# Attention and ternary feed-forward block: twenty down slabs summed earlier, five work orders changed, 24 down slabs kept on chip

**Trace summary.** How to read it: one execution, slowest core, us unless ns; L and a number is a source line. 1 busy time by engine, 2 the same in 40 slices (tenths; PEclk the granted TensorE clock), 3 DMA queues, 4 the chain that set the end, 5 groups by cost and what they waited for, 6 DMA issues and landing times.

```text
span 2671.4 us, 35001 instructions; the slowest of 8 cores (2632.3 to 2671.4 us)
## 1 busy us (share of the span) xinstructions
PE 2145.6 (80%) x12452; PEld 1086.9 (41%) x12452; DVE 1378.0 (52%) x1369; ACT 1367.7 (51%) x1365; POOL 58.3 (2%) x109
## 2 busy tenths in 40 slices
PE   3447765999897989897978888888882699999995
PEld 2333333556543434343433333333331455555542
DVE  5753332656534656555547777777761434333320
ACT  4555455889756766665655555555551322222210
POOL 0000000000000000000000000000000000100110
PEclk9667997999998999898989999999995899999997
DMA  6685749766568999999989999999977523333221
GB/s 191 189 260 182 189 140 224 254 235 243 200 207 301 292 296 291 273 279 282 276 227 275 274 277 278 276 277 276 277 222 250 192 87 111 111 104 110 80 63 41
DMA packets 154906, 574.99 MB, mean 215 GB/s; under 512 B 12016, under 2 KB 77680, under 8 KB 100208
## 3 DMA queue, kind: packets, MB, share of 16 engines
q1 hardware_dynamic: 145760, 529.74, 64.8%
q0 software_dynamic: 8976, 43.00, 7.2%
HBM read 523.41 MB, written 67.11 MB: 221 GB/s over the span
## 4 chain that ended last, share of the span: by engine, by line
PE 41%; DMA 18%; DVE 17%; ACT 10%; issue 9%; SPq 3%; DVEq 1%; ACTq 0%; POOL 0%; POOLq 0%
PE pd L432 17%; DMA wraw<-WuT 5%; DMA wdraw<-WdT 5%; DVE wt L834 5%; DVE wd8s L877 5%; PE qp L432 4%; PE pwo L432 4%; PE psS L432 4%; PE pav L432 3%; DMA wraw<-WgT 3%; ACT wsg L1052 3%; DMA z1r<-z_scr 3%; SPq L341 3%; ACT wdsg L1093 2%; PE pzw L432 2%
## 5 line engine op out<-in xcount | busy, mean ns | idle before, releaser
L432 PE MATMUL pu<-iaT,wt 128*128 128x512 bf16 x2048 | 481.3, 396 | 0.0
L432 PE MATMUL pg<-iaT,wt 128*128 128x512 bf16 x2048 | 454.7, 380 | 19.1 <-DVE wt L834 15.3
L432 PE MATMUL pd<-wd,y2T 128*128 128x512 fp8e4 x2048 | 458.1, 381 | 13.4 <-ACT sil L1108 13.1
L834 DVE SCALAR_TENSOR_TENSOR wt<-wraw,thrB,wsg 128x2048 fp8e4<-128x2048 f32 x128 | 296.5, 2349 | 68.5 <-ACT wsg L1052 68.4
L432 PEld LDWEIGHTS pu<-iaT,wt 128*128 128x128 fp8e4 x2048 | 208.6, 102 | 267.4 <-issue 46.1
L432 PEld LDWEIGHTS pg<-iaT,wt 128*128 128x128 fp8e4 x2048 | 200.3, 98 | 264.0 <-issue 26.2
L432 PEld LDWEIGHTS pd<-wd,y2T 128*128 128x128 bf16 x2048 | 198.6, 98 | 247.8 <-issue 24.2
L1024 ACT ACTIVATE attnU<-psS,ksc 128x1024 bf16<-128x1024 f32 x256 | 261.8, 1113 | 58.4 <-PE psS L432 57.6
L1052 ACT ACTIVATE wsg<-wraw,thrB 128x2048 bf16<-128x2048 f32 x128 | 250.8, 1994 | 32.4 <-DMA wraw<-WuT 15.2
L1112 ACT COPY y2T<-pt 128x1024 bf16<-128x1024 bf16 x64 | 64.7, 1011 | 313.8 <-PE pt L617 313.8
L910 DVE TENSOR_REDUCE zmx<-z 128x1 f32<-128x1024 f32 x64 | 78.1, 1220 | 274.7 <-ACT z L1120 274.7
(11 more groups left out here) (128 smaller groups left out, 2110.1 us busy)
## 6 DMA issues: line engine op xcount, KB each, us to landing
wraw<-WgT SPq DMA_DIRECT2D x128, 1024.0 KB, 14.4
wraw<-WuT SPq DMA_DIRECT2D x128, 1024.0 KB, 11.6
wdraw<-WdT SPq DMA_DIRECT2D x128, 1024.0 KB, 12.0
z_scr<-z1st SPq DMA_DIRECT2D x64, 512.0 KB, 12.5
z1r<-z_scr SPq DMA_DIRECT2D x64, 512.0 KB, 3.8
wd_scr<-wd8s SPq DMA_DIRECT2D x64, 256.0 KB, 5.3
wd<-wd_scr SPq DMA_DIRECT2D x8, 2048.0 KB, 26.7
xt<-x_own SPq DMA_DIRECT2D x8, 1024.0 KB, 7.9
```

Of the source, the lines that this page charges most:

```text
L432: return tensor.matmul(out, w, x, start=start, stop=stop, skip_group_check=skip)
L834: vector.scalar_tensor_tensor(wt[:, oc % 2, mi, :, :], wraw[:, sl, :], thrB[:, mi:mi + 1], wsg[:, mi, :], ALU.is_gt, ALU.min, saturate=Fal ...
```

**Timings so far.**

| stage | us from the start | length us | DMA GB/s |
|---|---|---|---|
| layer norm, keys, values | 0 to 231 | 231 | 215 |
| queries | 231 to 392 | 161 | 157 |
| attention, first part | 392 to 470 | 78 | 227 |
| attention, rest | 470 to 727 | 257 | 239 |
| output projection | 727 to 851 | 124 | 229 |
| gate and up, down sums | 851 to 1393 | 542 | 283 |
| gate and up, down ternary | 1393 to 2005 | 612 | 265 |
| down, start | 2005 to 2110 | 105 | 261 |
| down, token blocks | 2110 to 2671 | 561 | 88 |

**Computes.**

```python
x = layernorm(x)                                # per token, 2048 wide, 4 x 2048 tokens
# attention: 16 query heads, one key/value head of 128
q, k, v = heads(layernorm(x) @ Wq), *split(layernorm(x) @ Wkv)
q, k = l2norm(q) * 4, l2norm(k) * 4
s = layernorm(softmax(q @ k.T) @ v @ Wout)
# feed-forward, ternary weights: wq = clip(round(w / mean|w|), -1, 1) * mean|w|
def act_quant(t): return clip(round(t * 128 / max|t|), -128, 127) * max|t| / 128   # per token
gate = act_quant(x) @ ternary(w_gate).T         # 2048 -> 8192
up   = act_quant(x) @ ternary(w_up).T
mid  = silu(gate) * up
down = act_quant(hadamard_8192(mid)) @ ternary(w_down).T    # 8192 -> 2048
out  = x_in + s * silu(down)
```

**Modification.** The down slabs join the list of sums: 20 of the 64 are summed in front stages (32, 28, 64 and 24 slabs now), 44 in blocks 0 to 25 of the gate and up stage. In the query stage half of the slabs are summed on VectorE. The four slabs summed last are those that the gate and up stage needs first, so they are not loaded again. The output weights are loaded at heads 2, 5, 8 and 11 and no longer all together after the queries. In attention the products with the values are issued later and in groups, and the eviction of queries goes ahead of the square. The 64 ternary down slabs are made in blocks 27 to 61, one on VectorE before and one after the product of gate and up; ScalarE takes their signs ahead of the silu. Of them 24 stay on chip and are neither stored nor loaded back. The down stage makes one token block ready, starts its product, and interleaves the second and third block with it.

```diff
-SL_A, SL_B, SL_C, SL_D = 24, 20, 64, 20
+SL_A, SL_B, SL_C, SL_D = 32, 28, 64, 24
+N1 = SL_A + SL_B + SL_C + SL_D
+KD = N1 - NSL
+ND = 64 - KD
+OT = 26
+VALUES_AT = ((), (), (0,), (1,), (2,), (3,), (4, 5), (6,), (7,), (8,), (9,), (10, 11), (12,), (13,), (14,), (15,))
 NW, NG, QG = 8, 8, 8
+NRES = 24
+GRES = NRES // 8
...
+        wd8k = sbt_top("wd8k", [128, NRES, D], F8)
...
-            if oc < 30:
-                return range(64 * oc // 30, 64 * (oc + 1) // 30)
-            return range(64 + 2 * (oc - 31), 64 + 2 * (oc - 30)) if 31 <= oc < 63 else range(0)
+            if oc < OT:
+                return range(ND * oc // OT, ND * (oc + 1) // OT)
+            return range(ND + 64 * (oc - OT - 1) // (62 - OT), ND + 64 * (oc - OT) // (62 - OT)) if OT < oc < 63 else range(0)
...
-            return range(k0 + SL_D * t // 7, k0 + SL_D * (t + 1) // 7) if t < 7 else range(0)
+            return range(k0 + 6 + 3 * t, k0 + 9 + 3 * t) if 0 <= t < 6 else range(k0, k0 + 6) if t < 0 else range(0)
+
+        def slab_of(k):
+            if k >= N1 - 4:
+                return (0, 1, 64, 65)[k % 4]
+            return k + 2 if k < 62 else k + 4
+
+        def on_act(k):
+            return k < SL_A or k >= SL_A + SL_B + SL_C or (k < SL_A + SL_B and k % 2 == 0)
+
+        act_count = list(itertools.accumulate(int(on_act(k)) for k in range(N1)))
+        dve_count = [k + 1 - n for k, n in enumerate(act_count)]
...
-                sync.dma_start(out=wraw[:, k % 4, :], in_=(WgT, WuT)[k // 64][k % 64]).then_inc(ld_ring[k % 4], 16)
+                sync.dma_start(out=wraw[:, k % 4, :], in_=(WgT, WuT, WdT)[slab_of(k) // 64][slab_of(k) % 64]).then_inc(ld_ring[k % 4], 16)
...
+            for k in slabs_d(-1):
+                ldslab(k + 3)
             for t in range(TT):
                 for k in slabs_d(t):
-                    if k + 3 < NSL:
+                    if k + 3 < N1:
...
-                    if k >= 64:
-                        j = k - 64
-                        sync.wait_ge(wd_q, j + 1)
-                        sync.dma_start(out=wd_scr[:, j, :], in_=wd8s[:, j % 2, :]).then_inc(st_wd[j % 2], 16)
-                    if k + 2 < 128:
+                    if k >= ND:
+                        j = k - ND
+                        if j >= NRES:
+                            sync.wait_ge(wd_q, j + 1)
+                            sync.dma_start(out=wd_scr[:, j, :], in_=wd8s[:, j % 2, :]).then_inc(st_wd[j % 2], 16)
+                    if k + 2 < ND + 64:
...
-                if 2 <= m < 2 + NG:
-                    g = m - 2
-                    sync.dma_start(out=wd8[:, g * QG:(g + 1) * QG, :], in_=wd_scr[:, g * QG:(g + 1) * QG, :]
-                                   ).then_inc(ld_wd8[g], 16)
+                if NG - 1 <= m < 2 * NG - 1 - GRES:
+                    g = m - NG + 1 + GRES
+                    sync.dma_start(out=wd8[:, (g - GRES) * QG:(g - GRES + 1) * QG, :],
...
+            gpsimd.wait_ge(q_mm, 32)
+            gpsimd.wait_ge(q_trev, 32)
+            gpsimd.dma_start(out=goB[:], in_=g_outB).then_inc(ld_go, 16)
             for g in range(4):
-                gpsimd.wait_ge(q_mm, 32)
+                gpsimd.wait_ge(s_exp, TA * (3 * g + 2))
                 gpsimd.dma_start(out=wout[:, g * 4:(g + 1) * 4, :], in_=WoutG[g]).then_inc(ld_wo[g], 16)
...
-                values(n)
-                if n % TA == 3 and n >= TA:
+                if n % TA == 4 and n >= TA:
                     o_transp(n // TA - 1)
+                for kc in VALUES_AT[n % TA]:
+                    values(n - n % TA + kc)
             o_transp(H - 1)
...
+            for g in range(NG):
+                second(0, g)
+            transp(0, 0)
+            transp(0, 1)
+            for g in range(NG):
+                down(0, g)
+                if g < 3:
+                    transp(0, 2 * g + 2)
+                    transp(0, 2 * g + 3)
+                if g < 4:
+                    second(1, 2 * g)
+                    second(1, 2 * g + 1)
+                else:
+                    transp(1, 2 * g - 8)
+                    transp(1, 2 * g - 7)
+                    second(2, 2 * g - 8)
+                    second(2, 2 * g - 7)
+            for w in range(1, NW):
                 for g in range(NG):
-                    if w >= 0:
-                        down(w, g)
-                    if 0 <= w + 1 < NW:
+                    down(w, g)
+                    if w + 1 < NW:
                         transp(w + 1, g)
                     if w + 2 < NW:
...
+                for k in slabs_b(u):
+                    if not on_act(k):
+                        slab_sum(k)
...
+            def ternary_down(items):
+                for k in items:
+                    if k >= ND:
+                        j = k - ND
+                        vector.wait_ge(wd_sgn, j + 1)
+                        if j >= NRES + 2:
+                            vector.wait_ge(st_wd[j % 2], 16 * ((j - NRES) // 2))
+                        vector.scalar_tensor_tensor(wd8k[:, j, :] if j < NRES else wd8s[:, j % 2, :], wdraw[:, k % 3, :], thrB[:, 2:3],
+                                                    wdsg[:, j % 2, :], ALU.is_gt, ALU.min, saturate=False
+                                                    ).then_inc(wd_q, 1)
...
+                ternary_down(wd_items(oc)[:1])
+                if oc:
+                    z_low(oc - 1)
                 vector.wait_ge(u_mm, oc + 1)
                 vector.wait_ge(g_silu, oc + 1)
                 if oc:
                     vector.wait_ge(y_lo, oc)
                 vector.tensor_mul(yv[:], pu[:, :], sg[:, b, :]).then_inc(y_rdy, 1)
+                ternary_down(wd_items(oc)[1:])
...
+                if u >= 3:
+                    q_evict(u - 3)
                 scalar.wait_ge(q_mm, u + 1)
                 if u >= 2:
                     scalar.wait_ge(q_ss, u - 1)
                 scalar.activation(qsq[:, p, :], qp[u % 3][:, :], AF.Square).then_inc(q_sq, 1)
-                if u >= 3:
-                    q_evict(u - 3)
                 scalar.wait_ge(q_ss, u + 1)
...
+                for k in wd_items(oc):
+                    scalar.wait_ge(ld_wd[k % 3], 16 * (k // 3 + 1))
+                    if k < ND:
+                        if k:
+                            scalar.wait_ge(wd_abs, k)
+                        scalar.activation(wdsg[:, 0, :], wdraw[:, k % 3, :], AF.Abs, accum_out=wdabs[:, KD + k:KD + k + 1]
+                                          ).then_inc(wd_abs, 1)
+                    else:
+                        j = k - ND
+                        if j == 0:
+                            scalar.wait_ge(wd_thr, 1)
+                            scalar.wait_ge(wd_abs, ND)
+                        if j >= 2:
+                            scalar.wait_ge(wd_q, j - 1)
+                        scalar.activation(wdsg[:, j % 2, :], wdraw[:, k % 3, :], AF.Sign, bias=thrB[:, 2:3]
+                                          ).then_inc(wd_sgn, 1)
                 scalar.wait_ge(g_ev, oc + 1)
                 if oc >= 2:
                     scalar.wait_ge(y_rdy, oc - 1)
                 scalar.activation(sg[:, oc % 2, :], gs[:, oc % 2, :], AF.Silu).then_inc(g_silu, 1)
                 if oc:
                     z_high(oc - 1)
```

More of the change, by code:

```diff
@@ L1 @@
+import itertools
 import numpy as np
@@ L70, in sbt, with sbt_top @@
             return st.enter_context(nc.sbuf_tensor(nm, shp, dt))
+        def sbt_top(nm, shp, dt, st=es):
+            return st.enter_context(nc.sbuf_tensor(nm, shp, dt, side="right"))
         def pst(nm, shp, dt, st=es):
@@ L93, in build_program @@
         wsum = sbt("wsum", [128, 3], F32)
+        wdabs = sbt("wdabs", [128, AC], F32)
         amaxv = sbt("amaxv", [128, 1], F32)
@@ L187, in build_program @@
         wd8s = sbt("wd8s", [128, 2, D], F8, fx)
-        wdabs = sbt("wdabs", [128, AC], F32, fx)
         fx.close()
@@ L198, in build_program @@
         ph = ExitStack()
-        wd8 = sbt("wd8", [128, AC, D], F8, ph)
+        wd8 = sbt("wd8", [128, AC - NRES, D], F8, ph)
         z1r = sbt("z1r", [128, 3, QG, 2, 128], BF16, ph)
@@ L268, in slabs_d, with slab_out @@
             k0 = SL_A + SL_B + SL_C
-            return range(k0 + SL_D * t // 7, k0 + SL_D * (t + 1) // 7) if t < 7 else range(0)
+            return range(k0 + 6 + 3 * t, k0 + 9 + 3 * t) if 0 <= t < 6 else range(k0, k0 + 6) if t < 0 else range(0)
[7 more added lines that the diff above has]
+        dve_count = [k + 1 - n for k, n in enumerate(act_count)]
+        def slab_out(k):
+            n = slab_of(k)
+            return wabs[:, n:n + 1] if n < NSL else wdabs[:, n - NSL:n - NSL + 1]
         def wait_slab_used(eng, k):
[L272 to L275, removed]
+            if on_act(k):
+                eng.wait_ge(m_act, act_count[k])
             else:
-                eng.wait_ge(m_act, k - SL_C + 1)
+                eng.wait_ge(m_dve, dve_count[k])
         def wait_slab(eng, k):
@@ L316, in sync_prog @@
                     ldslab(k + 3)
```

(148 more changed lines are left out.)

**Outcome.** Run time went down by 8.9%.

The changed kernel takes 2432.31 us (median; 2429.51 to 2444.27) beside 2671.15 us of the kernel before on the same chip: an estimated ratio of 0.9115, 95% interval 0.907 to 0.916. The profiled execution spans 2428.0 us. Windows of its slowest core, one line a stage: layer norm; queries; attention; output projection; gate and up to the sum of the down slabs (26.5 blocks); gate and up to the end (37.5 blocks); start of the down stage; its rest. Columns as in the earlier trace rows.

A forecast was written before the change was run, and what follows sets the result against it. The prediction took loads to bound gate and up blocks 0 to 30, and a VectorE-ScalarE round blocks 31 to 63. Savings of 95 us there, 42 at down start and 30 in front sum to 167: 2,500 us, range 2,450 to 2,565.

The forecast's parts named there:

- the gate and up stage: Gate and up stage: 26 blocks at 15.8 us and 38 at 16.8 make 1,049 us, some 95 us less than 1,154.
- the front stages: Stages before gate and up: waits removed, up to 43.3 and 30.8 us, against 74 us of added slabs; 30 us net.
- The down stage: Start of down: 58.8 us of TensorE waiting for second Hadamard inputs, against more interleaved work; net 42 us less.
- the pace of the first part: Gate and up, 26 blocks with 44 down sums: 17.5 us a block falls to 15.8, just above TensorE's 15.4.
- The second part: Gate and up, last 38 blocks: shorter round and 24 slabs not stored bring 18.5 us a block to 16.8.
- the price of the slabs moved to the front: Front stages: twenty more 1 MB slabs cost 3.7 us each, 74 us at 283 GB/s, wherever DMA is already full.
- The other two terms: Front stages: query eviction order removes up to 43.3 us, spreading the output weights up to 30.8 us of waiting.
- The feared case: Front stages DMA-bound, paying 74 us in full; gate and up blocks stay at 18 us: 2,700 us; chance of slower 0.04.

**Why the prediction was wrong.**

It named the right direction and the right mechanisms, 2,500 us with a range of 2,450 to 2,565, and the kernel took 2,432. It forecast 167 us less and 239 were measured (243 between the profiled executions). Two terms were too small: the gate and up stage, 95 us forecast and 145 measured, and the front stages, 30 and 64. The down stage was put at 42 and gave 34.

**Main cause: two bounds in the gate and up stage, each lifted by another part of the change.** The stage fell from 1,167 to 1,022 us on the slowest cores, from 1,151 to 1,021 by the medians of the eight. Its first part, up to the sum of the down slabs, was bounded by transfers: with all 64 down sums back in it, its blocks take 17.0 us under the new order of work and under the old one alike, and cutting the down loads to 64 of 2048 columns with the engines' work kept took 518 us to 471. Its second part was bounded by a round, a chain that passes between VectorE and ScalarE and returns once a block: product of gate and up, high half of it (rounded), low half (the remainder), ternary weights, gate, ternary down slabs, product. The round took 18.93 us, and the part stayed as it was (645 beside 647 us) when the same loads were cut. Where the change sets the down slabs into VectorE's waiting time a round can take 14.68 us.

**The two parts need each other.** On the profile of this stage (sums of the medians of its parts), undoing the moved sums alone costs 97 us, undoing the order alone 92, undoing both 145. These runs come from another session, and a run of it in which only the output weights are loaded together again took 22 us more for this stage than the changed kernel; counted from that run the costs are 74, 70 and 123 us. Counted from the run with both undone, each part alone brings some 50 us, and both together 123 to 145. With the order undone a block of the second part takes 18.7 us, and 37.5 blocks lie in it in place of 33.5, so much of what the earlier sums save is given back. With the sums undone a block moves two down slabs instead of 1.8 and takes 17.9 us in place of 16.7; DMA is at 0.94 there, which fits a bound by transfers, but no run with cut loads shows it for this kernel.

**First failing step: the pace of the first part.** It was put at 15.8 us a block; measured were 14.9. Less than half of the difference is a wrong stretch. The old pace of 17.5 us was read from 851 to 1393 us, but the down sums ended at 1375: 520.7 us for 30.5 blocks are 17.1 us, and the same scaling by bytes gives 15.4 from it. (The step's own figures do not agree either: 4.2 MB at its 283 GB/s would be 14.8 us, or 15.6 in units of 2^20 bytes, in which a slab is 1 MB.) The rest is that neither bound it named was a floor. The 283 GB/s were the rate of the slowest core: in the same execution core 0 got 301 GB/s and took 494 us for this part. And TensorE's "478/31 = 15.4 us", 460.5/30.5 = 15.1 with the stretch put right, held products at half clock. Two chains of 32 products of one length, the first behind a wait of 11.09 us, in the kernel before (TensorE's timeline, and windows with the granted clock as the last figure but two):

```profile
1106.43 0.58 PE L432 MATMUL pz<-yhi,sh 128*128 128x512 bf16 x1 [11.09 <-DVE ylo L841]
...
1108.09 8.88 PE L432 MATMUL pu<-iaT,wt 128*128 128x512 bf16 x32
1116.81 7.07 PE L432 MATMUL pg<-iaT,wt 128*128 128x512 bf16 x32
```

```profile
1106.40:1112.00 5.60, 5.57 (x14) 2.00 (x15) 5.15 (x3) 2.17 (x2) 0.00 (x0) 0.52 1.05 231
1117.00:1123.00 6.00, 6.00 (x29) 2.74 (x28) 3.39 (x3) 6.00 (x5) 0.00 (x0) 1.00 1.03 332
```

Behind the wait the granted clock is 0.52, near the lower level of 1.2 GHz, then 1.00, or 2.4 GHz. TensorE's pace without waits is 14.68 us a block: so long are the rounds on average in the changed kernel with cut down loads, where TensorE waits 4.3 us in the whole second part of core 0. The Trainium skill (Perfetto Trace Analysis, Identifying the Most-Contended Engine) says that the busy share of matmuls is no good measure of how near TensorE is to its limit, as pipelined instructions look smaller; this case agrees that it misleads, but here by a busy time that was too large. The Trainium skill (DMA: Bandwidth & Descriptors, Specifications) gives about 358 GB/s of memory bandwidth per core; the most that a core got here in a part of the gate and up stage is 301.

**The second part was sized well after the change, badly before.** Forecast 16.8 us a block, measured 16.7. The forecast set it between TensorE's pace and the old one because the round would shrink and 24 slabs would not be stored; measured, the round no longer bounds it and transfers do, since cutting the down loads took it to 15.1 us. So the hit is in part luck. The stretch read as its old length began 18 us late and ended 16 us early, so the old pace was taken as 18.5 us and was 19.3. The stage after the change was put 27 us too high (1,049 beside 1,022); reading its old length as 1,154 us and not 1,167, and rounding the difference of 105 down to 95, make up the rest of the 50.

**Second failing step: the price of the slabs moved to the front.** Twenty slabs were priced at 3.7 us each, 74 us, wherever DMA is full. The other two terms, 43.3 and 30.8 us of waits removed, add up to the same 74, so the 30 us net were a choice between nothing and 74: some 44 us were charged. Between the changed kernel and the one with the twenty sums put back into the gate and up stage, the front stages differ by 4 us in layer norm, 6 in the queries and under 1 in each of the others (medians): some 11 us. DMA had room in those stages (shares 0.71, 0.56, 0.74 and 0.68 before), and the changed kernel runs them at 0.81, 0.79, 0.90 and 0.71. The front stages as a whole gave 64 us: the queries 23, attention 47, of which 30 return when the output weights are loaded together again, against 6 us more in the other two. The 23 us fit TensorE's wait for evicted queries, which fell from 43.3 to 21.4 us, but no run undid that order alone.

**The down stage was right in kind and near in size:** 42 us forecast, 59 less at its start and 25 more in its rest, 34 net. The forecast took 58.8 us of TensorE's waiting and set work against it that it did not price. The product starts 31 us after the first second-step product instead of 89; the work once done ahead of it is interleaved with it now. No run separates the slabs kept on chip from the new order of the token blocks.

**The feared case,** 2,700 us with DMA-bound front stages and a round that only moves, did not come: the front stages stayed at DMA shares of 0.90 and less, and the round could shrink by 4.25 us.

**What to carry to other kernels.**

Give each part of a long stage its own bound, and look for a round, a chain that passes twice between two in-order engines and comes back with one fixed period, before counting busy time: here no engine was full at 18.93 us. Work that waits for nothing belongs in that chain's gaps. Two changes that lift different bounds in one stage can be worth more together than apart: here some 50 us each alone, 123 to 145 together. Price moved transfers in the stage that takes them, not where the queue is full. And read a rate on all cores before calling it a limit: the slowest core showed 283 GB/s where another had 301.

**What was not expected of the hardware.**

Eight cores that load and store at once did not get one rate. In the first part of the gate and up stage before, cores 0 to 3 of one execution got 295 to 301 GB/s and cores 4 to 7 282 to 291, at DMA shares of 0.99 to 1.01, so the 283 that had looked like the limit was one core's. The first part of the changed kernel ran at 289 to 293 GB/s, but nearly at TensorE's pace; its second part, bounded by transfers, got 275 to 281. No run shows why the cores differ; with both parts undone all eight got 283 to 289 in the first part. In the run with both parts undone and cut loads, core 0 was granted a clock of 0.81 through the second part and core 2 one of 0.90, both between the levels of 1.2 and 2.4 GHz, and both took 645 us: at these clocks the round did not feel TensorE's, though on core 0 TensorE was busy 598 us of it.
